# Reordered beginning of a six-layer decoder kernel, with weight splits on another engine

**Profiler page.** One profiled execution on the slowest core, in us unless ns is written; L12 is line 12 of the kernel. 1 busy time (PEld: TensorE's weight loads), 2 busy tenths in 40 slices (PEclk: granted clock), 3 DMA queues, 4 the chain that ended last, 5 costly groups with the idle time before them and its releaser, 6 DMA issues. The chain is left out here.

```text
span 1774.6 us, 51825 instructions
## 1 busy us (share of the span) xinstructions
PE 1697.2 (96%) x18680; PEld 1334.8 (75%) x18680; DVE 1424.4 (80%) x5605; ACT 1327.5 (75%) x4530; POOL 941.7 (53%) x1933
## 2 busy tenths in 40 slices
PE   3999999999999999999999999999999999999985
PEld 2777777777777877777777777777777777777764
DVE  5888887888888788888888888888887888877753
ACT  2677877777777777777777787777787777788853
POOL 2455565555565554556554565554565555555522
PEclk8999999999999999999999999999999999999996
DMA  7100100010010010020010020010020000000000
GB/s 184 37 2 2 47 5 2 16 39 2 4 50 2 2 52 2 2 51 2 2 52 2 2 51 2 2 52 2 2 51 2 2 17 2 2 2 2 2 1 12
DMA packets 52906, 33.94 MB, mean 19 GB/s; under 512 B 21552, under 2 KB 50096, under 8 KB 51888
## 3 DMA queue, kind: packets, MB, share of 16 engines
q1 hardware_dynamic: 52656, 30.64, 6.3%
HBM read 30.11 MB, written 0.52 MB: 17 GB/s over the span
## 5 line engine op out<-in xcount | busy, mean ns | idle before, releaser
L1142 POOL TENSOR_SCALAR probs<-probs,row_inv 128x256 f32<-128x256 f32 x1536 | 731.9, 490 | 728.6 <-DVE row_inv L897 727.9
L766 ACT ACTIVATE probs<-scores,min_u 128x256 f32<-128x256 f32 x1536 | 718.0, 478 | 238.6 <-DVE min_u L887 236.4
L887 DVE CUSTOM_DVE_ANT_0 scores<-scores,neg_self 128x256 f32<-128x256 f32 x768 | 305.8, 449 | 47.5 <-PE scores L501 45.0
L887 DVE CUSTOM_DVE_ANT_0 scores<-scores,neg_cross 128x256 f32<-128x256 f32 x768 | 302.8, 451 | 29.7 <-PE scores L501 28.5
L766 ACT ACTIVATION_READ_ACCUMULATOR probs<-scores,min_u 128x1 f32 x1536 | 319.3, 208 | 0.0
L541 PE MATMUL turned<-ident,probs 64*128 64x64 f32 x6144 | 279.6, 230 | 2.2 <-POOL probs L1142 1.9
L541 PEld LDWEIGHTS turned<-ident,probs 64*128 64x128 f32 x6144 | 224.5, 139 | 51.2 <-POOL probs L1142 4.4
L902 DVE COPY probsT<-turned 128x512 f32<-128x512 f32 x384 | 260.4, 678 | 1.6 <-PE turned L541 1.6
L908 DVE TENSOR_TENSOR q_lo<-q_ps,q_hi 128x256 fp32r<-128x256 f32 (+1 forms) x384 | 212.8, 554 | 52.9 <-ACT q_hi L785 34.4
L774 ACT ACTIVATE probsT<-turned 128x512 f32<-128x512 f32 x384 | 237.7, 619 | 0.0
L897 DVE RECIPROCAL row_inv<-row_sum 128x2 f32<-128x2 f32 x768 | 121.1, 158 | 114.7 <-ACT probs L766 114.3
(11 more groups left out here) (182 smaller groups left out, 3327.4 us busy)
## 6 DMA issues: line engine op xcount, KB each, us to landing
w_qkv<-in_sa_kv SPq DMA_DIRECT2D x6, 1024.0 KB, 7.0
w_qkv<-in_sa_q SPq DMA_DIRECT2D x6, 512.0 KB, 4.4
w_o<-in_sa_ow SPq DMA_DIRECT2D x6, 512.0 KB, 4.1
cw<-in_ca_qT SPq DMA_DIRECT2D x6, 512.0 KB, 6.3
cw<-in_ca_ow SPq DMA_DIRECT2D x6, 512.0 KB, 7.0
cw<-in_ca_kvT SPq DMA_DIRECT2D x24, 128.0 KB, 4.4
w_up<-in_ff_w SPq DMA_DIRECT2D x6, 256.0 KB, 2.7
w_down<-in_ff_w SPq DMA_DIRECT2D x6, 256.0 KB, 3.2
```

Of the source, the lines that this page charges most:

```text
L766: e = nc.scalar.activation(probs[:, slot, r, :], scores[:, score_bank(s, j), r, :], ACT.Exp, bias=min_u[:, slot, r:r + 1], scale=-1.0, acc ...
L887: d = nc.vector.tensor_tensor_reduce(out=scores[:, score_bank(s, j), r, :], in0=scores[:, score_bank(s, j), r, :], in1=neg_cross[:, b, :] ...
L1142: g = nc.gpsimd.tensor_scalar(probs[:, slot, r, :], probs[:, slot, r, :], row_inv[:, slot, r:r + 1], 1.0, ALU.mult, ALU.mult)
```

**Timings so far.**

| | before |
|---|---|
| median of 3 runs | 1774.99 us (1772.43 to 1777.11) |
| profiled execution's own time | 1776.47 us |
| its span in the trace | 1774.6 us |
| TensorE (PE) busy | 1697.2 us, 96% |
| VectorE (DVE) busy | 1424.4 us, 80% |
| ScalarE (ACT) busy | 1327.5 us, 75% |
| GpSimd (POOL) busy | 941.7 us, 53% |

**Computes.**

```python
B, S, TD, SD, L, H, D, FF = 4, 256, 128, 64, 6, 16, 64, 512
def mha(s, t, kv_w, q_w, o_w, o_b, mask):
    k, v = split(s @ kv_w, 2); q = t @ q_w            # 16 heads of 64
    scores = where(mask == 0, -1e9, q @ k.T * D ** -0.5)
    return (softmax(scores) @ v) @ o_w + o_b
def layer(t):                                          # six times
    tn = ln(t, norm_g, norm_b); t = mha(tn, tn, sa_kv, sa_q, sa_ow, sa_ob, tgt_mask) + t
    tn = ln(t, norm_g, norm_b); t = mha(src, tn, ca_kv, ca_q, ca_ow, ca_ob, src_mask) + t
    tn = ln(t, pre_g, pre_b);   return t + (relu(tn @ w1 + b1) @ w2 + b2)
```

**Patch.** The beginning is reordered, and the splits of the weights change engines.

- Loads: the norm's gain and bias go ahead of the self-attention weights; K and V weights are two loads with semaphores of their own, and so are the two masks.
- Beginning: ScalarE makes the high parts of the query and key weights and of the first norm, VectorE the low parts; GpSimd splits `v`'s weights. The queries of pairs 0 to 3 go to `q_ps`, `turned[:, 1]`, `out_ps` and `q_ps` again; the first three wait for no release of a bank. The mask of sequence 0 is made first; those of the other sequences, the cross mask, the normalising of sequence 1 and the split of the source move into the warm steps, and so do the two `v` fillers.
- Every layer: the 14 splits of the weights (4 of `v`, 8 of queries and keys, 2 of the MLP) move from VectorE to GpSimd, behind its scaling in the same steps.

```diff
-START = [("norm_self", 0, 0), ("v", 0, 0), ("v", 0, 1)]
+START = [("norm_self", 0, 0)]
-    [("norm_self", 1, 0), ("v", 0, 2), ("v", 0, 3), ("v", 1, 0), ("v", 1, 1)])}
-WARM_NORMS = {STEPS + 2: 2, STEPS + CUT - 1: 3}
+    [("v", 0, 0), ("v", 0, 1), ("norm_self", 1, 0), ("v", 0, 2), ("v", 0, 3), ("v", 1, 0), ("v", 1, 1)])}
+WARM_NORMS = {STEPS + 2: 2, STEPS + 5: 3}
...
+        start_q = [q_ps, turned[:, 1], halves(out_ps[:, :]), q_ps]
...
-            q.dma_start(w_qkv[:, 1:3, :], t["sa_kv"][l].rearrange("r (a m) -> r a m", a=2)).then_inc(self_loaded, 16)
+            q.dma_start(w_qkv[:, 1, :], t["sa_kv"][l][:, 0:H * D]).then_inc(qk_loaded, 16)
+            q.dma_start(w_qkv[:, 2, :], t["sa_kv"][l][:, H * D:2 * H * D]).then_inc(v_loaded, 16)
@@ tensor
-            queries(first, STEPS, waited=True)
-            queries(first, STEPS + 1)
+            queries(first, STEPS, free=0)
+            queries(first, STEPS + 1, start_q[1], free=0)
             pair_scores(first, STEPS)
-            queries(first, STEPS + 2)
-            queries(first, STEPS + 3)
-            for n, f in enumerate(START[1:]):
-                filler(None, f, (1, 1) if n == 0 else None, start_banks[1 + n])
+            queries(first, STEPS + 2, start_q[2], free=0)
+            queries(first, STEPS + 3, free=1)
             steps(first)
@@ scalar
+            def first_hi(part):
+                if part == 0:
+                    act.wait_ge(qk_loaded, 16 * QK_DMAS)
+                i, at = part % 2, slice(part // 2 * 256, (part // 2 + 1) * 256)
+                nc.scalar.activation(qk_hi[:, i, at], w_qkv[:, i, at], ACT.Copy).then_inc(qk_hi_ready, 1)
+            first_hi(0)
+            first_hi(1)
+            act.wait_ge(consts_loaded, 32)
+            act.wait_ge(proj_ready, 1)
+            nc.scalar.activation(tn_hi[:, 0, :], start_bank[:, 0:S], ACT.Identity, ...).then_inc(tn_hi_ready, 1)
+            nc.scalar.activation(tnT[:, :], start_bank[:, 0:S], ACT.Identity, ...).then_inc(proj_taken, 1)
+            for part in range(2, 6):
+                first_hi(part)
+            take_q(seg, STEPS)
+            take_q(seg, STEPS + 1, start_q[1])
+            first_hi(6)
+            first_hi(7)
+            exps(seg, STEPS, 0)
+            take_q(seg, STEPS + 2, start_q[2])
+            exps(seg, STEPS, 1)
+            take_q(seg, STEPS + 3)
@@ vector, in the steps
-                    if seg.plan is PLAN and s - SPLIT_V in range(4):
-                        split_v(s - SPLIT_V, seg.layer + 1)
-                    if seg.plan is PLAN and s in SPLIT_QK:
-                        split_qk(SPLIT_QK[s], seg.layer + 1)
-                    if s - SPLIT_UP in range(2):
-                        split_up(s - SPLIT_UP, seg.layer)
+                    if seg.plan is WARM and s == STEPS:
+                        normalise(1, 1)
+                    if seg.plan is WARM and s == STEPS + 1:
+                        mask(neg_self[:, 1:B].rearrange("p a b c -> p (a b c)"))
+                    if seg.plan is WARM and s == STEPS + 4:
+                        dve.wait_ge(cross_mask_loaded, 16)
+                        mask(neg_cross[:, :, :].rearrange("p a b -> p (a b)"))
+                        dve.wait_ge(neg_ready, 3)
+                    if seg.plan is WARM and s == STEPS + 7:
+                        dve.wait_ge(ctx_loaded, 16 * 3)
+                        split(srcT[:, :, :], src_hi[:, :, :], src_lo[:, :, :], src_hi_ready, src_split, 0)
@@ vector, the beginning
-            for part in range(4):
-                split_qk(part, 0)
-            take_q(seg, STEPS)
-            take_q(seg, STEPS + 1)
-            dve.wait_ge(masks_loaded, 32)
...
-            for part in range(4, PAIRS):
-                split_qk(part, 0)
-            for i in range(4):
-                split_v(i, 0)
-            for n in (1, 2):
-                take_v(n, START[n], start_banks[n])
-            stats(1, 1)
-            normalise(1, 1)
-            dve.wait_ge(ctx_loaded, 16 * 3)
-            split(srcT[:, :, :], src_hi[:, :, :], src_lo[:, :, :], src_hi_ready, src_split, 0)
+            dve.wait_ge(qk_loaded, 16 * QK_DMAS)
+            first_lo(0)
+            first_lo(1)
+            dve.wait_ge(tn_hi_ready, 1)
+            dve.wait_ge(proj_taken, 1)
+            nc.vector.tensor_tensor(tn_lo[:, 0, :], tnT[:, :], tn_hi[:, 0, :].bitcast(F32), ALU.subtract).then_inc(tn_ready, 1)
+            first_lo(2)
+            first_lo(3)
+            dve.wait_ge(masks_loaded, 16)
+            mask(neg_self[:, 0].rearrange("p a b -> p (a b)"))
+            take_q(seg, STEPS)
+            first_lo(4)
+            take_q(seg, STEPS + 1, start_q[1])
+            first_lo(5)
+            dve.wait_ge(neg_ready, 1)
+            shift(seg, STEPS, 0)
+            shift(seg, STEPS, 1)
+            first_lo(6)
+            take_q(seg, STEPS + 2, start_q[2])
+            invert(seg, STEPS, 0)
+            first_lo(7)
+            take_q(seg, STEPS + 3)
+            invert(seg, STEPS, 1)
+            stats(1, 1)
             steps(seg)
@@ gpsimd
+            def split(whole, hi, lo, hi_ready, ready, n):
+                nc.gpsimd.tensor_scalar(hi, whole, 1.0, 1.0, ALU.mult, ALU.mult).then_inc(hi_ready, 1)
+                pool.wait_ge(hi_ready, n + 1)
+                g = nc.gpsimd.tensor_tensor(lo, whole, hi.bitcast(F32), ALU.subtract)
...
                         scale_probs(seg, s + 1, 0)
                         scale_probs(seg, s + 1, 1)
+                    if seg.plan is PLAN and s - SPLIT_V in range(4):
+                        split_v(s - SPLIT_V, seg.layer + 1)
+                    if seg.plan is PLAN and s in SPLIT_QK:
+                        split_qk(SPLIT_QK[s], seg.layer + 1)
+                    if s - SPLIT_UP in range(2):
+                        split_up(s - SPLIT_UP, seg.layer)
...
             root(0, 0)
-            split_tn(START.index(("norm_self", 0, 0)), 0, 0)
+            for part in range(4):
+                split_v(part, 0)
```

More of the change, by code:

```diff
@@ L363, in decoder_kernel @@
         flat = lambda a: a.rearrange("p a b -> p (a b)")
-        start_banks = [flat(turned[:, 0]), proj[:, :], out_ps[:, :]]
+        start_bank = flat(turned[:, 0])
+        start_q = [q_ps, turned[:, 1], halves(out_ps[:, :]), q_ps]
         e_a = [turned[:, 0], turned[:, 1], scores[:, 2], halves(out_ps[:, :])]
         e_b = [scores[:, 0], scores[:, 1], q_ps[:, :, :], halves(proj[:, :])]
-        x_loaded, consts_loaded, masks_loaded = sem("x_loaded"), sem("consts_loaded"), sem("masks_loaded")
+        x_loaded, consts_loaded = sem("x_loaded"), sem("consts_loaded")
+        masks_loaded, cross_mask_loaded = sem("masks_loaded"), sem("cross_mask_loaded")
         ctx_loaded, e_loaded = sem("ctx_loaded"), sem("e_loaded")
-        self_loaded, attw_loaded, mlp_loaded = sem("self_loaded"), sem("attw_loaded"), sem("mlp_loaded")
+        qk_loaded, v_loaded = sem("qk_loaded"), sem("v_loaded")
+        attw_loaded, mlp_loaded = sem("attw_loaded"), sem("mlp_loaded")
         ident_zeroed, ident_ready = sem("ident_zeroed"), sem("ident_ready")
-        cw_zeroed, neg_ready = sem("cw_zeroed"), sem("neg_ready")
+        cw_zeroed, neg_ready, none_ready = sem("cw_zeroed"), sem("neg_ready"), sem("none_ready")
         half_ready = sem("half_ready")
@@ L394, in decoder_kernel @@
         stored = sem("stored")
-        SELF_DMAS, ATTW_DMAS, MLP_DMAS = 2, 8, 7
+        QK_DMAS, ATTW_DMAS, MLP_DMAS = 2, 8, 7
         pairs = "(c r) m -> r c m"
@@ L405, in load_self @@
         def load_self(q, l):
-            q.dma_start(w_qkv[:, 0, :], t["sa_q"][l]).then_inc(self_loaded, 16)
-            q.dma_start(w_qkv[:, 1:3, :], t["sa_kv"][l].rearrange("r (a m) -> r a m", a=2)).then_inc(self_loaded, 16)
+            q.dma_start(w_qkv[:, 0, :], t["sa_q"][l]).then_inc(qk_loaded, 16)
+            q.dma_start(w_qkv[:, 1, :], t["sa_kv"][l][:, 0:H * D]).then_inc(qk_loaded, 16)
+            q.dma_start(w_qkv[:, 2, :], t["sa_kv"][l][:, H * D:2 * H * D]).then_inc(v_loaded, 16)
         def load_attw(q, l):
@@ L435, in _ @@
             col = lambda n: t[n].rearrange("(r a) -> r a", a=1)
-            load_self(sp, 0)
             sp.dma_start(norm_gb[:, 0:1], col("norm_g")).then_inc(consts_loaded, 16)
             sp.dma_start(norm_gb[:, 1:2], col("norm_b")).then_inc(consts_loaded, 16)
+            load_self(sp, 0)
             sp.dma_start(neg_self[:, :, :, :].bitcast(I32),
@@ L441, in _ @@
             sp.dma_start(neg_cross[:, :, :].bitcast(I32).rearrange("p b k -> p (b k)"),
-                         t["mask_cross"].rearrange("b a k -> a (b k)").partition_broadcast(P)).then_inc(masks_loaded, 16)
+                         t["mask_cross"].rearrange("b a k -> a (b k)").partition_broadcast(P)).then_inc(cross_mask_loaded, 16)
             for j in range(2):
@@ L504, in pair_scores, with queries @@
                                 mm.then_inc(scores_ready, 1)
-            def queries(seg, s, waited=False):
+            def queries(seg, s, bank=q_ps, free=None):
```

(111 more changed lines are left out.)

**Estimate beforehand.** TensorE was taken to pace the steady layers, with idle time to regain only in the beginning. A 15.5 us gain, minus 2 and minus 1.5, left 12 us, with nothing counted for the layers: 1763 us, between 1756 and 1770.

**Effect.** The kernel now needs 1.4% less time.

| | before | after |
|---|---|---|
| median | 1774.36 us (1772.43 to 1777.11, 4 runs) | 1749.05 us (1747.19 to 1749.86, 4 runs) |
| profiled execution's own time | 1776.47 us | 1747.19 us |
| its span in the trace | 1774.6 us | 1745.1 us |
| TensorE busy | 1697.2 us | 1689.0 us |
| VectorE busy | 1424.4 us | 1368.1 us |

The kernel became 25.3 us faster: the ratio is 0.9855, with a 95% interval of 0.9838 to 0.9872. The two profiled executions lie 29.3 us apart, since one is near the slow end of its runs and the other is the fastest of its four; so stages of the traces add up to more than the medians.

What follows compares the result with a forecast made beforehand.

Steps and rivals of the forecast that it cites:

- the earlier first warm step: Beginning: the first warm step starts near 20.5 us in place of 36.04, a gain of 15.5 us.
- the 3.5 us to be lost again: Warm steps: minus 2 us for two v fillers returning, minus 1.5 for the first pair's less hidden chain and late masks or loads.
- VectorE gets freer, but TensorE is full there, so I count nothing.: Steady layers: TensorE is busy 790.70 of 800 us, so splits leaving VectorE were counted as no gain.
- the splits fit into GpSimd's gaps: Layers: a split costs GpSimd 1.14 us, fourteen times a layer, and fits its idle time of about 1.9 us a step.
- The feared 40 us of loss: Layers: some 80 splits delay scaling and TensorE's turning by 0.5 us each; about 1803 us; slower had chance 0.05.
- the start of the first warm step: Beginning: first queries at 12 us, 7 us of queries and scores, about 1.5 us for query halves; start near 20.5 us.
- the one named: Warm steps: less hidden first pair's chain, and late masks or last attention loads making a step wait; minus 1.5 us.

**Why the prediction was right in direction and too small in size.**

1763 us was forecast and 1749.05 us measured: 12 us of gain against 25.3. The main cause of the difference lies in the layers, which were counted as nothing: with nothing but the layers' weight splits put back on VectorE the kernel took 1760.2 us, so 11.15 us of the gain come from taking them out of VectorE's program order. The other 14.2 us (25.3 - 11.15) are the beginning's, where 12 were forecast. About half of them is VectorE's order too: with its old order of masks, splits and norm in the beginning alone the kernel took 1755.97 us, 6.9 us more. What makes the rest of the beginning's gain stays open in part. In the terms of the forecast's sum, read from the two traces up to the last weight load: the earlier first warm step gave 16.2 us for 15.5, the 3.5 us to be lost again were a gain of 0.6, and the layers gave 11.0 us for 0.

- **Wrong: "VectorE gets freer, but TensorE is full there, so I count nothing."** This is the step that failed: the splits leaving VectorE in the layers were put at no gain. TensorE's busy time of 790.70 in 800 us was read as no room. But 9.3 us were open in that stretch alone, and in the changed kernel the same window shows 794.90 us and 8970 matmuls in place of 8915. The loss was in a few steps of each layer: four steps that took 4.07, 4.94, 4.34 and 4.50 us shrank by 0.48 to 0.81 us, one shrank by 0.19 us and three by 0.05 to 0.07, two grew by 0.14 and 0.29 us, the others hardly moved, and a layer went from 275.0 to 272.8 us. Those steps hold a split or come behind a step that does. A split of 0.27 + 0.62 us stood ahead of the next pair's shift, which in one of them began 2.00 us after the step's scores instead of 1.00, and the exponential behind it 2.89 us after them instead of 1.91; inversion, scaling and turning came later with it, in that step or the next. GpSimd's scalings are slower beside a split (1.09 us for two in place of 0.94), but that is a small share: one of the four steps is 0.48 us longer with its scalings at an undisturbed 0.93 us. And a kernel with the splits on GpSimd and a spare 0.68 us copy on VectorE in the split steps took 1764.65 us with scalings of 482 ns each, so VectorE's time alone can cost that much, if not in all the same steps. The Trainium skill says in Perfetto Trace Analysis, Identifying the Most-Contended Engine, that matmul busy time is not a good measure of how near TensorE is to its limit, because pipelined instructions look smaller in the trace. No run here shows that effect, and none is needed: the 0.8% that a layer gave back fits into the 1.2% of the stretch in which TensorE was plainly idle (9.3 of 800 us).

- **Right: the splits fit into GpSimd's gaps.** 407 + 730 ns measured for a split of query or key weights, 415 + 729 forecast from the norm's splits; the scalings became no slower. The feared 40 us of loss, GpSimd's splits delaying the turning, did not appear.

- **Right: the start of the first warm step.** 20.5 us was forecast and 19.84 us measured, though kernels with this same beginning started that step between 18.50 and 21.01 us. The two `v` fillers and the 7.21 us wait ahead of them no longer stand in front of it, and the first of them, now in the warm steps, waits for nothing. That VectorE's line made the wait is shown: with VectorE's old order of masks, splits and norm TensorE waits 6.34 us for the splits of v's weights, now in the first warm step (1755.97 us); with those splits alone on VectorE it waits 3.33 us (1751.16 us). The first warm step itself starts at 21.34 us with the old order, and at 22.25 us with a single bank for the first queries (1751.4 us, with runs that overlap those of the changed kernel). No run brought back the whole old beginning.

- **Too large: the 3.5 us to be given back in the warm steps.** From the first warm step to pair 12 the kernel before took 55.95 us (36.04 to 91.99) and the changed one 55.32 us, although two `v` fillers were added to it. The old warm steps had stalls and low granted clocks of their own, means of 0.80 from 36 to 40 us and of 0.57, close to the lower level of 1.2 GHz, from 44 to 48 us. And from pair 9 to pair 12 the kernel before took 17.02 us against 14.83, behind a last warm step in which VectorE made the statistics and the norm of sequence 3 and waited 0.82 us for GpSimd; the change makes these earlier, and no run tried that alone. A loss did come, but not the one named: TensorE waits 3.22 us for the source's split at the end of the warm steps, with a granted clock of 0.68 behind it. With that wait moved 8 steps on the kernel took 1746.39 us, 2.7 us less.

**What to carry to other kernels.**

An engine that is 98.8% busy by its modelled spans can still lose time in single steps: line up the starts of the same step in two traces, or compare steps with and without the extra work, before an effect is counted as nothing. Work with no urgency, such as preparing the next layer's weights, can go to an engine whose line has a gap in that step, even if it takes longer there (1.14 us on GpSimd, 0.70 to 0.89 us on VectorE). And when work is moved out of a beginning, look for the waits on it that stood safely behind it: here a wait at the head of the layers, which had been free, cost 2.7 us.

**What the runs showed of the hardware that was not expected.**

VectorE's weight splits, a copy and a subtraction from SBUF to SBUF, and GpSimd's scaling hold each other up. Two scalings take 0.94 us beside VectorE's copies out of PSUM, 1.10 us beside a weight split of 256 columns, and 2.26 us beside the source's split of 1024 columns (0.67 and 1.38 us on VectorE, at 58.14 to 60.23 us of the trace after); a split's subtraction on VectorE takes 0.62 us beside a scaling and 0.42 to 0.43 us alone, in the old beginning, while GpSimd stands still. The Trainium skill says in SBUF — State Buffer, Who interferes with whom, that VectorE's casts and copies in a two-port mode, and its instructions with two SBUF inputs, contend with GpSimd for one pair of ports, and that other VectorE instructions don't. These rows agree: the splits slow the scalings, and the copies out of PSUM do not. In the layers it cost little here: the scalings' mean is 490 ns in the kernel before, with the splits on VectorE, and 484 ns after.
